# The end of the second layer's mixer and the start of its expert stage in one schedule, with another layout for the threshold search

**Profiler page.** The page is one execution under the profiler, slowest core; times in us unless marked ns, Lnnn a source line. Parts: engine busy times, 40 slices in busy tenths (PEclk is TensorE's granted clock), DMA queues, the critical chain, the costliest instruction groups (busy, mean ns, idle before and its releaser), DMA issues. The chain is left out here.

```text
span 1016.1 us, 19505 instructions
## 1 busy us (share of the span) xinstructions
PE 871.9 (86%) x6482; PEld 769.7 (76%) x6482; DVE 653.8 (64%) x1704; ACT 444.8 (44%) x914; POOL 220.7 (22%) x233
## 2 busy tenths in 40 slices
PE   5569887799999967899989998956999799999994
PEld 3346654799999966788778777835878699999994
DVE  2447765766666545576777767745676588887871
ACT  1446654433333324565654665522211155555551
POOL 4511110200000010213122312221000134454442
PEclk9978989799999977999999999985699899999997
DMA  3983550000000000000000000003400356666651
GB/s 96 284 206 94 116 130 11 2 1 1 2 0 0 1 0 1 1 2 1 2 1 2 0 0 0 2 0 81 137 16 24 98 177 204 209 225 220 222 168 16
DMA packets 28486, 69.90 MB, mean 69 GB/s; under 512 B 7978, under 2 KB 20042, under 8 KB 26026
## 3 DMA queue, kind: packets, MB, share of 16 engines
q1 hardware_dynamic: 21514, 60.99, 19.5%
q0 software_dynamic: 6912, 8.13, 4.1%
HBM read 57.97 MB, written 11.14 MB: 68 GB/s over the span
## 5 line engine op out<-in xcount | busy, mean ns | idle before, releaser
L637 DVE SCALAR_TENSOR_TENSOR ta_sq<-ta_sq,causal 128x512 f32<-128x512 f32 x96 | 66.9, 711 | 48.0 <-ACT ta_sq L546 46.2
L183 POOL TENSOR_TENSOR rstd<-vareps,neg_half 128x2 f32<-128x2 f32 x32 | 23.3, 729 | 320.9 <-DVE vareps L161 320.8
L546 ACT ACTIVATE ta_sq<-bank 128x512 f32<-128x512 f32 x96 | 56.4, 598 | 62.4 <-PE bank L440 62.1
L2044 POOL DMA_INDIRECT out<-ec_y,ec_ids x32 | 54.8, 1712 | 92.4 <-ACT ec_y L2296 87.5
L1000 DVE SCALAR_TENSOR_TENSOR h<-bank,re_comb,h 128x192 f32<-128x192 f32 (+1 forms) x128 | 47.5, 413 | 40.7 <-PE bank L823 39.2
L2196 PE MATMUL bank<-ec_wd,ec_act_e 128*128 128x192 f32 x384 | 70.2, 325 | 0.0
L2475 DVE TENSOR_TENSOR ec_wgu_low<-ec_wgu,ec_wgu_high 128x512 fp32r<-128x512 f32 x96 | 66.2, 693 | 2.9
L879 ACT ACTIVATE re_relu<-bank 128x512 f32<-128x512 f32 x56 | 33.4, 596 | 78.2 <-PE bank L785 78.0
L440 PE MATMUL bank<-ta_qs,ta_ks 96*128 96x256 bf16 x192 | 39.8, 307 | 29.1 <-DMA ta_ks<-qk_parts 24.9
L2183 PE MATMUL bank<-ec_xgt_high,ec_wgu_high 128*128 128x256 f32 x192 | 60.2, 314 | 2.9 <-DVE ec_xgt_high L2481 2.9
L2196 PEld LDWEIGHTS bank<-ec_wd,ec_act_e 128*128 128x128 f32 x384 | 61.8, 190 | 0.0
(11 more groups left out here) (283 smaller groups left out, 2671.6 us busy)
## 6 DMA issues: line engine op xcount, KB each, us to landing
ec_wgu<-in_wgu SPq DMA_DIRECT2D x16, 1536.0 KB, 7.3
ec_wd<-in_wd SPq DMA_DIRECT2D x16, 576.0 KB, 3.8
qk_parts<-ta_parts SPq DMA_DIRECT2D x8, 576.0 KB, 3.0
ta_ks<-qk_parts SPq DMA_DIRECT2D x48, 96.0 KB, 4.5
ta_qs<-qk_parts SPq DMA_DIRECT2D x8, 288.0 KB, 3.9
w<-in_w SPq DMA_DIRECT2D x1, 1792.0 KB, 7.7
w<-in_w SPq DMA_DIRECT2D x1, 1728.0 KB, 11.7
ta_qs<-qk_parts SPq DMA_DIRECT2D x8, 192.0 KB, 4.2
```

The costliest lines, as they stand in the source:

```text
L546: act.activation(sq[:, (AJ * s + hd) % NSQ, :, :], pscore[hd % 2][:, :].rearrange("p (t n) -> p t n", t=TT), ACT.Square, bias=1.0, scale=0 ...
L637: dve.scalar_tensor_tensor(out=one, in0=one, scalar=1.0, in1=m.causal[:, :, :], op0=ALU.add, op1=ALU.mult).then_inc(weighted, 1)
L2044: pool.indirect_dma_start(out[:, :], bass.IndirectOffsetOnAxis(ap=ids[:, s, t:t + 1], axis=0), y[:, s, t, :], None, compute_op=ALU.add).th ...
```

**Starting point.**

| what | value |
|---|---|
| median of 3 runs | 1019.37 us (1018.8 to 1020.48) |
| profiled execution, its own time | 1017.89 us |
| its span in the profile | 1016.1 us |
| TensorE busy with matmuls | 871.9 us (86%) |
| VectorE busy | 653.8 us (64%) |
| ScalarE busy | 444.8 us (44%) |
| GpSimd busy | 220.7 us (22%) |

**Computes.**

```python
# mixer, its end, per head of 36 channels
hn = (hh - mean) / jnp.sqrt(var + eps)
h = hn.reshape(b, s, d) * norm_w + skip * x_conv
h_tokens += (h * jax.nn.silu(z)) @ W_down
# expert choice: x is the layer norm of h_tokens, (2048, 192)
scores = jax.nn.sigmoid(x @ gate_weight.T)            # 16 experts
topk_score, topk_ids = jax.lax.top_k(scores.T, 256)   # each expert picks 256 tokens
xg = x[topk_ids]
gate = jax.nn.silu(jnp.einsum('ecd,efd->ecf', xg, Wg))
up = jnp.einsum('ecd,efd->ecf', xg, Wu)
out = jnp.einsum('ecf,edf->ecd', gate * up, Wd) * topk_score[..., None]
y = jnp.zeros((n, d)).at[topk_ids.reshape(-1)].add(out.reshape(-1, d))
shared = jax.nn.silu(x @ Ws_g.T) * (x @ Ws_u.T) @ Ws_d.T   # 384 hidden channels
h_tokens + y + shared
```

**Patch.** The barrier between the mixer and the expert stage goes. The helper class `HeadOut` holds the end of a mixer tile, with the same instructions as before; for the last tile it is called from within the expert stage. `NormAhead` gives each tile its own buffers for the norm; the norm statistics of tiles 0 to 6 are computed among the heads of the last mixer tile, those of tile 7 after its addition. Layer norms, scores and the first shared steps are placed around the last tile's end, in unrolled code. The scores are transposed once, so that a partition is one expert and one chunk of tokens (8 chunks x 16 experts) with 256 scores; a round makes three compare-and-sum instructions, and one 4-column matmul adds the chunks of each expert. Equal scores and places are numbered by a scan along the partition plus one sum over earlier chunks. Each round now has one shared step and up to half of a tile's down projection. The first expert's weights are split during the rounds, `ws_gu` has its own buffer, and the second expert's gate and up weights are loaded before the stores of the shared output. Four weight buffers of the first layer are given back before the mixer.

```diff
+class NormAhead(Norm):
...
+    def dve_stats(self, dve, b):
+        st = Steps(dve, self.stats_steps, 2 * TT, b)
+        h = tiles(self.m.h, b)
+        for t in range(TT):
+            st.mark(dve.bn_stats(self.stats[:, b, t, :], h[:, t, :]))
+        for t in range(TT):
+            st.wait(t + 1)
+            st.mark(dve.bn_aggr(self.moments[:, b, t, :], self.stats[:, b, t, :]))
+        st.end()
+        st.wait()
+        dve.tensor_scalar(self.vareps[:, b, :], self.moments[:, b, :, 1], LN_EPS, None,
+                          ALU.add).then_inc(self.root_in, 1)
+    def pool(self, pool, b):
+        pool.wait_ge(self.root_in, b + 1)
+        pool.tensor_tensor(self.rstd[:, b, :], self.vareps[:, b, :], self.m.neg_half[:, 0:TT],
+                           ALU.pow).then_inc(self.root, 1)
+    def dve_apply(self, dve, b, xn):
+        h = tiles(self.m.h, b)
+        dve.wait_ge(self.root, b + 1)
+        for t in range(TT):
+            last = dve.tensor_scalar(xn[:, t, :], h[:, t, :], self.moments[:, b, t, 0:1], self.rstd[:, b, t:t + 1],
+                                     ALU.subtract, ALU.mult)
+        last.then_inc(self.xn, 1)
...
+class HeadOut:
...
+    def pool_scale(self, pool, b):
...
+    def pe_turn_back(self, pe, b):
...
+    def pe_down(self, pe, b):
...
+    def dve_stats(self, dve, b, s):
...
+    def dve_center(self, dve, b):
...
+    def dve_scale(self, dve, b):
...
+    def dve_gate(self, dve, b, s):
...
+    def dve_add(self, dve, b):
...
-                        back(*prev)
+                        heads.pool_scale(pool, prev[0])
                     if nxt:
                         skip(*nxt)
+                    else:
+                        for k in range(B - 1):
+                            next_norm.pool(pool, k)
...
+                        if hd < MH - 1 and not nxt:
+                            dve.wait_ge(h_added, hd + 1)
+                            next_norm.dve_stats(dve, hd)
+                    if not nxt:
+                        dve.wait_ge(norm.turned, B)
+                        for k in range(2):
+                            next_norm.dve_apply(dve, k, m.xn[:, k, :, :])
...
+        xn_rest = sb("xn_rest", [P, B - 2, TT, D])
...
-        ws_flat = wgu[0:C, 1, :, :, :].rearrange("p a k f -> p (a k f)")[:, 0:2 * KD * FS]
-        m.ws_gu = ws_flat.rearrange("p (a k f) -> p a k f", a=2, k=KD)
-        m.loads[4].append((ws_flat, a["ws_gu"]))
...
+        STEP = 3
+        EARLY = 6
+        FIRST = 7
+        FIRST_WEIGHTS = (3, 4, 6, 7, 9)
...
-                pipeline(sp, store_x, store_rows, store_scores)
                 load_gate_up(0, 0)
+                for b in range(2):
+                    store_x(b)
                 load_down(0, 0)
+                load_gate_up(1, 1)
                 load_down(1, 1)
-                by_pairs(sp, store_y, B)
-                load_gate_up(1, 1)
+                for b in range(2, B):
+                    store_x(b)
+                store_scores()
+                for b in range(B):
+                    store_y(b, b % 2)
...
+                heads.pool_scale(pool, B - 1)
...
+                def shared(n):
+                    b, i = n // KS, n % KS
+                    pe.wait_ge(xt_kept, b + 1)
+                    if EARLY <= n < EARLY + 2:
+                        pe.wait_ge(heads.out_steps, heads.OUTS * B)
+                    over(pe, sh_act, n - 1 if n < EARLY else n - 3 if n >= EARLY + 2 else 0)
+                    for part in range(2):
+                        for k in range(KD):
+                            last = pe.matmul(shared_bank(n)[:, part * T:(part + 1) * T],
+                                             m.ws_gu[:, part, k, i * P:(i + 1) * P], xt_all[:, k, b * T:(b + 1) * T],
+                                             start=(k == 0), stop=(k == KD - 1))
+                    last.then_inc(sh_gu, 1)
...
+                def turn_scores():
+                    pe.wait_ge(scored, 2)
+                    for t in range(TT):
+                        last = pe.transpose(turns[1][:, t * P:(t + 1) * P],
+                                            score[:, t, :, :].rearrange("p b e -> p (b e)"), m.ident[:, :])
+                    last.then_inc(scores_turned, 1)
+                def count_above(r):
+                    pe.wait_ge(compared, 3 * (r + 1))
+                    pe.matmul(turn[:, 0:4], m.same_expert[:, :], count[:, :], start=True, stop=True).then_inc(counted, 1)
+                def sum_picks():
+                    pe.matmul(turn[:, 4:5], m.same_expert[:, :], picks[:, 0:1], start=True, stop=False)
+                    pe.matmul(turn[:, 4:5], m.same_earlier[:, :], picks[:, 1:2], start=False, stop=True).then_inc(summed, 1)
+                def sum_chosen():
+                    pe.matmul(turn[:, 5:6], m.same_earlier[:, :], picks[:, 2:3], start=True, stop=True).then_inc(summed, 1)
+                def turn_places():
+                    pe.wait_ge(placed, 1)
+                    for t in range(TT):
+                        last = pe.transpose(turns[1][:, t * P:(t + 1) * P], rank[:, t * P:(t + 1) * P], m.ident[:, :])
+                    last.then_inc(places_turned, 1)
...
+                turn_x(0)
+                turn_x(1)
+                choose(0)
+                shared(0)
+                shared(1)
+                choose(1)
+                turn_x(2)
+                shared(2)
+                choose(2)
+                heads.pe_turn_back(pe, B - 1)
+                turn_x(3)
+                shared(3)
+                choose(3)
+                heads.pe_down(pe, B - 1)
+                turn_x(4)
+                turn_x(5)
+                choose(4)
+                choose(5)
+                turn_x(6)
+                shared(4)
+                choose(6)
+                turn_x(7)
+                shared(5)
+                choose(7)
+                m.wait_load(pe, 4)
+                pe.wait_ge(setup, 2)
+                shared(6)
+                turn_scores()
+                for r in range(ROUNDS):
+                    shared(FIRST + r)
+                    count_above(r)
+                    if r % KS > 0:
+                        shared_down(r // KS, r % KS - 1)
+                shared(22)
+                sum_picks()
+                shared(23)
+                sum_chosen()
+                shared_down(5, 0)
+                shared_down(5, 1)
+                turn_places()
+                shared_down(6, 0)
+                shared_down(6, 1)
+                find(0, 0)
+                shared_down(7, 0)
+                shared_down(7, 1)
...
+                copy_xt(0)
+                copy_xt(1)
+                shared(0)
+                shared(1)
+                copy_xt(2)
+                shared(2)
+                copy_xt(3)
+                shared(3)
+                copy_xt(4)
+                copy_xt(5)
+                copy_xt(6)
+                shared(4)
+                exp_logits(0, B - 1)
+                copy_xt(7)
+                exp_logits(B - 1, B)
+                shared(5)
+                shared(6)
+                copy_scores()
+                for r in range(ROUNDS):
+                    shared(FIRST + r)
+                    if r in FIRST_WEIGHTS:
+                        raise_weights(0, 0, FIRST_WEIGHTS.index(r))
+                shared(22)
+                shared(23)
...
+                        dve.wait_ge(round_steps, STEP * r - 1)
+                        dve.tensor_tensor(trial[:, :], m.bits[:, r, :], thr[:, 0:1].bitcast(I32).broadcast_to([P, 4]),
+                                          ALU.bitwise_or).then_inc(round_steps, 1)
+                        dve.wait_ge(round_steps, STEP * r)
+                    for j in range(3):
+                        dve.tensor_scalar(above[:, j, :], by_expert[:, :], tried(r)[:, j:j + 1].bitcast(F32), 0.0,
+                                          ALU.is_ge, ALU.add, accum_out=count[:, j:j + 1]).then_inc(compared, 1)
...
+                def take_bits(r):
+                    dve.wait_ge(counted, r + 1)
+                    dve.scalar_tensor_tensor(out=reached[:, :], in0=turn[:, 0:4], scalar=float(CAP),
+                                             in1=tried(r).bitcast(F32), op0=ALU.is_ge, op1=ALU.mult
+                                             ).then_inc(round_steps, 1)
+                    dve.wait_ge(round_steps, STEP * r + 1)
+                    dve.tensor_reduce(thr[:, :], reached[:, :], AX_X, ALU.max).then_inc(round_steps, 1)
...
+                    dve.wait_ge(round_steps, STEP * ROUNDS - 1)
+                    dve.tensor_scalar(eq[:, :], by_expert[:, :], thr[:, 0:1], 0.0, ALU.is_equal, ALU.add,
+                                      accum_out=picks[:, 1:2]).then_inc(picked, 1)
+                    dve.tensor_scalar(gt[:, :], by_expert[:, :], thr[:, 0:1], 0.0, ALU.is_gt, ALU.add,
+                                      accum_out=picks[:, 0:1]).then_inc(picked, 1)
+                    dve.wait_ge(picked, 1)
```

(212 more changed lines are left out.)

537 lines of the change are left out of this document (201 added, 336 removed).

**Forecast.** The chain from the last mixer head through the search, longer than TensorE's 74 us of work, was taken as the bound: first expert 40 us earlier, 3 us given back, 1019.4 - 37 = 982 us, range 967 to 999 us.

**Outcome.** New time over old: 0.9638, so faster.

The changed kernel takes 983.48 us (median of 4 runs, 981.2 to 984.49) against 1019.92 us; the ratio is 0.9638, with a 95% interval of 0.9614 to 0.9662, so 36.4 us less. The profiled execution, the fastest of the four, took 981.2 us; its span is 979.4 us.

The account below looks back on a forecast made before the run.

Parts of the forecast that it names:

- the first expert multiplication: End of the stretch after the last mixer head: predicted to start at 770 us of the span, 40 us earlier than 810.5.
- early norm statistics: Among the last mixer heads: two of 0.35 us a tile, 1.3 us with small steps, load VectorE; 3 us given back.
- TensorE's remaining work: Last mixer head to first expert multiplication: 57 us of shared steps and down projections plus 17 us estimated, 74 us.
- The start of the seam: End of the last mixer head, where the change begins to act: put near 672 us of the span.
- The tile's end with norms and scores: Last mixer tile's end with its norm and scores: runs to about 707 us, while 7 shared steps pass.
- The rounds: Expert search: compares, small VectorE steps and 1.73 to 2.7 us of TensorE, about 2.9 us each; 15 make 43 us.
- The compares: In each search round: three, estimated at 0.45 us each from the two of 0.55 us before.
- Numbering to the first index: After the search: numbering the tokens and the first index take about 14 us.
- gather to the first multiplication: Ahead of the first expert multiplication: gather and transposition take about 6 us.
- the floor: First expert multiplication: TensorE's 74 us of work alone would put it near 746 us; the chain was held to be longer.
- The way to a slower kernel: Last tile's end through the rounds: clock stays at half, 74 us become 148 us, time 1035 us; slower given 0.03.

**Why the prediction was right, and which of its steps were mis-sized.**

The prediction was 982 us (967 to 999); measured were 983.5 us against 1019.9. It put the first expert multiplication at 770 us of the span, or 773 us with the 3 us that it gave back for the early norm statistics; the trace has 774.1, and 810.5 before. The mechanism, TensorE's remaining work moved into the waits at the seam, was right. That the sum came out so near is in part luck: its steps missed in both directions.

The main cause is overlap. Between the last mixer head and the search, TensorE stood in a row of waits, idle 20.0 and busy 28.3 of 48.3 us at a granted clock of 0.52; with norms, scores and seven shared steps placed into the waits of the last tile's end, the stretch takes 28.4 us, with TensorE idle 1.6 and busy 26.8 us at 1.00. With the last tile's end alone run by itself again, the stretch took 46.6 us and the kernel 999.8 us: in these traces 18.2 of the 19.9 us gained there come with the order, and 16.3 us by the medians of the whole time. Of the 18.2 us, 9.4 are waits of TensorE; the other 8.8 are the same matmuls at granted clocks of 0.50 and 0.80, so the order also held the clock up.

- The start of the seam, predicted at 672 us, was mis-sized: the last head's transposition ended at 676.2 us in the trace before and at 686.6 us in the profiled execution after. The prediction gave 3 us for the early statistics. The last mixer tile, in which they run, took up to its last weighting 54.8 us in all three profiled kernels without them and 56.1 to 57.0 us in the five with them, so they cost 1.3 to 2.2 us. Of the rest, 4.8 us arose in one mixer tile in which the clock stood at 0.50 for 10 us, and 3.7 us ahead of the mixer, where no run shows the cause.
- The tile's end with norms and scores, predicted at 35 us with seven shared steps in it, took 28.4 us with those seven.
- The rounds were predicted at 2.9 us each, 43 us; they took 38.7 us, 2.6 us each. The compares were sized well: three take 1.20 us in the timeline, 0.40 us from start to start, for 1.35 us estimated. The sum was not: it let the times of TensorE and VectorE add up in part, while TensorE was busy 37.4 and VectorE 35.4 of the 38.7 us at the same time.
- Numbering to the first index, predicted at 14 us, took 12.6; gather to the first multiplication, predicted at 6 us, took 7.8. From the last head to the first multiplication 98 us were predicted and 87.5 measured. These 10.5 us made up for a start that was 11.6 us late (686.6 us for 675, with the 3 us counted). That the two misses nearly cancel is the luck in the sum.
- TensorE's remaining work, put at 74 us, was 73.6 us up to the first gather index (26.8 + 37.4 + 9.4 in the three stages). The last of the eight down projections, 3.3 us in a stage with a granted clock of 0.56, came behind it, so the floor was read nearly rightly.
- The way to a slower kernel, a clock that stays at half, did not come about: the granted clock was 1.00 from the last head to the first gather index. It was near, though. Without the seven early shared steps it fell to 0.50 ahead of the search, and the stretch from the last head to the first expert multiplication took 107.7 instead of 87.5 us in the profiled execution. And with small unused VectorE instructions added to each round, the clock fell to 0.50 for some microseconds ahead of the rounds, where nothing had been changed: last head to first compare took 30.9 instead of 28.4 us.

The search gained 18.0 us, and not through one thing. TensorE's busy time in it fell from 53.0 to 37.4 us. Three of its 18 shared steps moved ahead, 5.2 us at 1.73 us each. The counting fell from sixteen matmuls a round to one: putting fifteen unused ones back into each round cost 4.9 us. The Trainium skill, "TensorE: Matmul & The Clock Gate", section "Wait — 56ns, not 53.3ns?", states that matmuls do not follow each other faster than about 25 ns however few columns they have; the trace agrees, with sixteen of 48 columns in 0.40 us. The search before began at half clock: with the clock held at 1.00 in the old order it took 55.9 instead of 56.7 us. TensorE's idle time in the search fell from 3.7 to 1.3 us. VectorE counts too: 3.7 us more on its chain lengthened the changed rounds by 2.3 us. The runs do not divide what remains, as none has the new layout of the scores in the old order, or the old layout in the new order.

The stretch behind the last threshold gained 6.3 us, and the other four of the seven early steps left it: six shared steps with 11.2 us of TensorE's time stood in it before, two with 3.8 us after.

In the old order the clock by itself is a small part: small unused matmuls that held it at 0.92 took 4.2 us off the first stretch (48.3 to 44.1 us) and the kernel to 1014.9 us. In the new order, where TensorE is busy 26.8 of 28.4 us, it weighs more, as the 8.8 us above show.

**What to carry to other kernels.**

Where a loop ends in a chain of short steps and the next stage begins with independent work, add up the work that the bounding engine still has to do and compare it with the stretch: here 74 us of TensorE stood in 134 us, and the change came to within 14 us of it. Look at what sets the granted clock before work is taken from an engine: the fill can count twice, once as work done and once as clock held. Here seven steps of 1.73 us, 12 us, moved from the waits to behind the search, cost 20.2 us in the traced execution. Compare kernels by stages between marks when the part in front varies by more than the effect, and expect a stage to vary as well: the same first stretch took 28.4, 28.4 and 30.9 us in three traces.

**What the runs showed of the hardware that was not expected.**

- Less work on TensorE made a stretch longer. In the kernel before, with 14 of 16 counting matmuls of each round left out, the search took 64.3 instead of 56.7 us at a mean granted clock of 0.78 instead of 0.96. In the pieces looked at, TensorE had waited 1.3 us for a compare before the clock went to 0.50. The Trainium skill, "TensorE: Matmul & The Clock Gate", section "What's actually happening", says that "the default state is throttled, and activity releases the throttle"; the trace agrees in that the clock came back while TensorE was busy without a gap, from 758 to 766 us. In the kernel without early shared steps TensorE was busy 21.5 of the 24.5 us ahead of the search, and the clock stood at 0.50 throughout.
- The same instructions of the fifth mixer tile ran at 1.00 in six profiled kernels and for about 10 us at 0.50 in two, where the tile took 39.9 instead of 35.1 us. The last head ended anywhere between 676.2 and 687.8 us.
- A compare that also sums is followed by a read of its accumulator of 0.09 us in the timeline, and three such compares of 256 elements start 0.40 us apart; of the plain compares of 384 elements before, two took 1.02 us together.
